# Two banks instead of three for the scores of an attention loop, and banks of their own for the projections

## The chip, the cores and the metric

One Trainium2 chip, 8 NeuronCores, one program on each. The time is that of the slowest core, from the device's own clock, in microseconds. TensorE multiplies matrices into PSUM, ScalarE does activations such as exp, VectorE does elementwise work and reductions, GpSimd and SyncE issue DMAs here. PSUM has 8 banks per core, each of 512 fp32 columns.

## The reference

One layer: layer norm, causal attention with 16 heads of 64, and a gated feed-forward network, joined by a product.

```python
xn = _layernorm(x, axis=-1)                     # x: 4 x 4096 x 1024
q = split_heads(xn @ Wq) + pos ; k = split_heads(xn @ Wk) + pos
v = split_heads(xn @ Wv)
scores = einsum('bhqd,bhkd->bhqk', q, k) * 1024 ** -0.5   # causal mask
s = (softmax(scores) @ v) @ Wo
g = silu(ffn(xn))                               # int32 weights / 127, hidden 3072
x = x + s * g
```

## The kernel before

Two cores share a batch element: each owns 2048 of the 4096 query rows, as four blocks of 512 (QBS), and computes all keys and values for itself. In order of time a core normalises its own rows, runs the feed-forward network and spills its result, normalises all 4096 rows while it projects Q, runs the attention (the stage here), and at last multiplies by Wo and adds up.

The attention loops over 8 pairs of heads (NP), and in a pair over 4 query blocks j, which meet 8, 16, 24 and 32 chunks of 128 keys (ext). A chunk c goes through this chain:

- scores (L839): two matmuls, one per head, of 512 columns each, into the two-bank PSUM tile SC2[c % 3];
- exp (L853): one ScalarE activation of 128 x 1024 from SC2 into the bf16 buffer expb[c % 3];
- mask (L866): for the last 8 chunks of a block two VectorE multiplies in place, one per head;
- AV (L885): two matmuls with the values, which add up in AVps over all chunks of the block. The values have a column of ones, so row 64 of AVps is the sum for the normalisation. Both AV matmuls of a chunk wait for the later of the two mask multiplies.

All engines run their queues in order, and the program writes the order out: scores of chunk c, then AV of chunk c-2. The wait for a free SC2 tile is the exp of chunk c-3, that for a free expb buffer the AV of chunk c-3.

Between a block's last AV and its normalisation stands a part of the next pair's projections, `kv_phase(p + 1, j)`: for j = 0 and 1 each half of K (8 groups of eight 512-column matmuls in all, L711, VectorE adds the position at L719), for j = 1 also eight one-row sums of squares (L732 multiply, L739 matmul, L745 reduce) for a bound on the scores, for j = 2 and 3 each 16 chunks of V (eight 128-column matmuls, L773, copied by VectorE at L781), for j = 3 also the table of exp biases (L806, L815). All of these use SC2[0..2] in turn. The last pair has no such part; the first pair's four parts run ahead of the loop.

The normalisation: ScalarE takes Ln and exp of the sums (L908, L915), two matmuls with a row of ones (L922) spread them over 64 partitions into the two halves of SC2[0], VectorE copies these to sRS (L931) and multiplies AVps by them (L939) into the result. The scores of the next block's chunk 0 go into SC2[0] and wait for L931; the AV of its chunk 0 waits for L939, which reads AVps.

PSUM in this stage: SC2 three times two banks, AVps two banks, 8 in all.

Of the kernel before, what the change touches and what calls it, by code (L numbers as in the profile page):

```python
# [9 lines left out]
F32 = mybir.dt.float32  # L10
# [3 lines left out]
ALU = mybir.AluOpType  # L14
# [158 lines left out]
def build_program(cfg):  # L173
# [40 lines left out]
    with ExitStack() as top:  # L214
# [12 lines left out]
        BIG0 = e(nc.sbuf_tensor("BIG0", [128, big0c], BF16))  # L227
        b5set = 2 * S + 2 * KVC * 130 + 4 * EC * 128 + 3 * 2 * QBS + 512 + QBS
        big1c = max(NHC * E, b5set)
# [14 lines left out]
        o = 0  # L244
# [7 lines left out]
        o += 4 * EC * 128  # L252
        expb = [BIG1[:, o + i * 2 * QBS: o + (i + 1) * 2 * QBS] for i in range(3)]
        o += 3 * 2 * QBS
        sSQ = BIG1[:, o:o + 512]
# [107 lines left out]
        with ExitStack() as phb0:  # L363
# [178 lines left out]
            with ExitStack() as phc:  # L542
# [114 lines left out]
                with ExitStack() as ph5:  # L657
# [5 lines left out]
                    SC2 = [p5(nc.psum_tensor(f"SC2_{i}", [128, 2 * QBS], F32))  # L663
                           for i in range(3)]
                    AVps = [p5(nc.psum_tensor(f"AVps{i}", [65, QBS], F32))
                            for i in range(2)]

                    ttri = P.op("SY", ld(sTRI[:], d["tri"]),
# [3 lines left out]
                              bm_free=[None, None],  # L672
                              sc2=[None, None, None],
                              av_free=[None, None],
                              expb_free=[tok_f2T] * 3,
                              sl_free=[None] * 4, bm_tok=[None, None],
# [6 lines left out]
                    def kv_phase(p, phase):  # L683
# [14 lines left out]
                        if phase in (0, 1):  # L698
                            kgr = (range(0, NKG - NKG // 2) if phase == 0
                                   else range(NKG - NKG // 2, NKG))  # L700
                            for kg in kgr:
                                bi = kg % 3
                                bank = SC2[bi]
                                last = None
                                for ec in range(EC):
                                    last = P.op(
                                        "T", lambda t, o=bank[:, 0:KW],
                                        l=Wsl[par][:, ec, :],
                                        r=xn_kv[:, ec, kg * KW:(kg + 1) * KW],
                                        st_=(ec == 0), sp=(ec == EC - 1):  # L710
                                        t.matmul(o, l, r, start=st_, stop=sp),  # L711
                                        waits=[kv["twv"], tok_xnkv,
                                               st["sc2"][bi], tok_b4V],
                                        inc="sT" if ec == EC - 1 else None)
# [7 lines left out]
                                st["sc2"][bi] = tev  # L722
                                kv["lastk"] = last
                                kv["ktok"] = tev
                        if phase == 1:
# [3 lines left out]
                            for kg in range(NKG):  # L729
                                tsq = P.op("V", lambda v, o=sSQ[:, 0:KW],  # L730
                                           a=Kp[par][:, kg * KW:(kg + 1) * KW]:
                                           v.tensor_tensor(o, a, a, ALU.mult),  # L732
                                           waits=[st["sc2"][kg % 3],
                                                  st["sq5_free"], kv["ktok"]],
                                           inc="sV")
                                bi = kg % 3
                                tmm = P.op("T", lambda t, bi=bi,
                                           o=SC2[bi][0:1, 0:KW]:
                                           t.matmul(o, sONE[:], sSQ[:, 0:KW],  # L739
# [5 lines left out]
                                           v.reduce_max(sMK[0:1, col:col + 1],  # L745
                                                        SC2[bi][0:1, 0:KW],
                                                        axis=AX.X),
                                           waits=[tmm, rm_tok], inc="sV")
                                st["sc2"][bi] = trd
                                if kg == 0:  # L750
# [9 lines left out]
                        if phase in (2, 3):  # L760
                            crange = (range(0, KVC - KVC // 2) if phase == 2
                                      else range(KVC - KVC // 2, KVC))
                            for c in crange:
                                bi = c % 3
                                bank = SC2[bi]
                                last = None
                                for ec in range(EC):
                                    last = P.op(
                                        "T", lambda t, o=bank[:, 0:128],
                                        l=xn_kv[:, ec, c * 128:(c + 1) * 128],  # L770
                                        r=Wsl[2 + par][:, ec, :],
                                        st_=(ec == 0), sp=(ec == EC - 1):
                                        t.matmul(o, l, r, start=st_, stop=sp),  # L773
                                        waits=[kv["twv"], tok_xnkv,
                                               st["sc2"][bi]],
                                        inc="sT" if ec == EC - 1 else None)
# [6 lines left out]
                                           inc="sV")  # L783
                                st["sc2"][bi] = tev
                                if c == KVC - 1:
                                    st["sl_free"][2 + par] = last
                                kv["lastv"] = tev
                        if phase == 3:
# [14 lines left out]
                            for j in range(4):  # L803
                                lastb = P.op(
                                    "T", lambda t, j=j:
                                    t.matmul(SC2[0][:, j:j + 1], sOR[0:1, :],  # L806
                                             sBSB[0:1, j:j + 1],
                                             start=True, stop=True),
                                    waits=[t3, tok_consts, st["sc2"][0]],
                                    inc="sT" if j == 3 else None)  # L810
                            bm_tok = None
                            for j in range(4):
# [4 lines left out]
                                        sWL[:, j * KVC:(j + 1) * KVC],  # L817
                                        SC2[0][:, j:j + 1], None, ALU.add),
# [4 lines left out]
                            st["sc2"][0] = bm_tok  # L823

                    def attention(p):
                        par = p % 2
                        for j in range(4):
# [4 lines left out]
                            def emit_sc(c):  # L832
                                bi = c % 3
                                lm = None
# [39 lines left out]
                            def emit_av(c):  # L874
                                bi = c % 3
                                lm = None
# [18 lines left out]
                            for c in range(ext):  # L895
                                emit_sc(c)
                                if c >= 2:
                                    emit_av(c - 2)
                            for c in range(max(0, ext - 2), ext):
                                emit_av(c)  # L900
# [5 lines left out]
                            for h in range(2):  # L906
# [14 lines left out]
                                    "T", lambda t, h=h, rp=rp:  # L921
                                    t.matmul(SC2[0][0:64, h * QBS:(h + 1) * QBS],  # L922
                                             sOR[0:1, 0:64], sRCP[rp + h][0:1, :],
                                             start=True, stop=True),
                                    waits=[tl2, tok_consts, st["sc2"][0]],
                                    inc="sT" if h == 1 else None)
                                st["rcp_free"][rp + h] = tbc[h]
                            for h in range(2):
                                tcp[h] = P.op(
                                    "V", lambda v, h=h:  # L930
                                    v.tensor_copy(sRS[h * 64:(h + 1) * 64, :],  # L931
                                                  SC2[0][0:64,
                                                         h * QBS:(h + 1) * QBS]),
                                    waits=[tbc[1], st["rs_free"]], inc="sV")
                            st["sc2"][0] = tcp[1]
                            for h in range(2):
# [128 lines left out]
```

How the kernel before makes its waits and increments, by code:

```python
            def body(eng):  # L152
                hw = self.hw[qn]
                for fn, waits, inc, amt in ops:
                    for (sn, val) in waits:
                        if val > hw.get(sn, 0):
                            eng.wait_ge(self.sems[sn][0], val)
                            hw[sn] = val
                    ins = fn(eng)
                    if inc is not None:
                        ins.then_inc(self.sems[inc][0], amt)
```

## Time and profile before

| what | value |
|---|---|
| median of 3 runs | 2523.07 us (2522.22 to 2526.29) |
| profiled execution | 2523.05 us |
| its span, slowest core (core 4) | 2521.4 us |
| the other cores' spans | 2513.1 to 2521.3 us |
| mean granted TensorE clock, by core | 0.852 to 0.857 |
| busy share of the span: TensorE matmuls, ScalarE, VectorE | 68%, 37%, 33% |

A busy share is a mean over stages with different limits, so the stages are read one by one. In the rows below L853 is line 853 of the kernel; names such as SC and BIG leave out buffer numbers (BIG holds K, V and the expb buffers). PE is TensorE's matmul, PEld its weight load, ACT is ScalarE, DVE VectorE. A row of a time line joins the instructions of one line that follow each other; [idle before <-releaser] tells how long the engine had waited and for whom. A duration covers an instruction's full latency, so two that follow each other can overlap by a little.

### The profile page before, as it was taken

The numbers are of one execution on the slowest core, as the hardware profiler recorded it, in microseconds if no ns is written. First come the engines' busy times: TensorE is split into PE (matmuls) and PEld (weight loads), VectorE is DVE, ScalarE is ACT, GpSimd is POOL, SyncE is SP. The second block draws the span as 40 slices with busy tenths as digits, with TensorE's granted clock in tenths as the row PEclk, the third lists the DMA queues.
The fourth block names the chain that finished last, engine by engine and source line by source line (L and its number), as shares of the span: only waits on it lengthen the run. The fifth ranks groups of instructions, "written<-read, shape, count | busy, mean of one in ns | idle before, by whom it ended". The sixth has DMA issues, their size and how long they took to land. (4 is left out here: it accounts for less than half of the span.)

```text
span 2521.4 us, 26171 instructions; the slowest of 8 cores (2513.1 to 2521.4 us)
## 1 busy us (share of the span) xinstructions
PE 1716.9 (68%) x9002; PEld 701.7 (28%) x9088; DVE 833.5 (33%) x1746; ACT 933.1 (37%) x1125; POOL 87.4 (3%) x135
## 2 busy tenths in 40 slices
PE   1178988889981244447687777868768687777853
PEld 0134444444430111114133231322313233221221
DVE  4533333330005544434323332232333323322133
ACT  3311111111003311111475565746656476467500
POOL 0011101000000000000000000000000000000000
PEclk9999999999995566777798797988989789888876
DMA  2253433320115211120000000000000000010154
GB/s 77 61 60 41 48 38 47 42 26 34 50 57 110 75 42 42 42 34 9 4 1 6 3 5 5 1 9 1 5 5 5 1 1 1 1 34 1 58 179 164
DMA packets 75136, 89.87 MB, mean 36 GB/s; under 512 B 52994, under 2 KB 53122, under 8 KB 74882
## 3 DMA queue, kind: packets, MB, share of 16 engines
q0 software_dynamic: 62768, 45.62, 11.6%
q1 hardware_dynamic: 12242, 42.57, 5.3%
q8 instruction: 78, 1.28, 0.2%
q14 instruction: 48, 0.39, 0.1%
HBM read 100.24 MB, written 16.78 MB: 46 GB/s over the span
## 5 line engine op out<-in xcount | busy, mean ns | idle before, releaser
L853 ACT ACTIVATE BIG<-SC,sBM 128x1024 bf16<-128x1024 f32 x640 | 658.3, 1154 | 394.8 <-PE SC L839 320.4
L885 PE MATMUL AVps<-BIG 128*65 128x512 bf16 x1280 | 431.7, 422 | 105.5 <-DVE BIG L866 56.6
L839 PE MATMUL SC<-BIG 64*128 64x512 bf16 x1280 | 274.6, 445 | 53.3 <-DVE BIG L931 52.3
L866 DVE TENSOR_TENSOR BIG<-BIG,sTRI 128x512 bf16<-128x512 bf16 x256 | 97.5, 422 | 596.9 <-ACT BIG L853 596.9
L485 ACT ACTIVATE sSG<-Gps 128x512 bf16<-128x512 f32 x96 | 57.3, 597 | 378.6 <-PE Gps L471 378.6
L471 PE MATMUL Gps<-RA,wgT 128*128 128x512 bf16 x752 | 194.9, 404 | 1.3 <-issue 0.6
L885 PEld LDWEIGHTS AVps<-BIG 128*65 128x65 bf16 x1280 | 97.3, 114 | 316.0 <-issue 315.8
L481 PE MATMUL Ups<-RA,wuT 128*128 128x512 bf16 x744 | 180.5, 381 | 1.3
L347 PE MATMUL Tpsb<-sID,BIG 128*128 128x128 bf16 x256 | 32.4, 306 | 200.2 <-DVE BIG L332 200.2
L525 PE MATMUL Dps<-BIG 128*128 128x512 bf16 x752 | 165.1, 379 | 2.2 <-PEq L164 1.4
L490 DVE TENSOR_TENSOR BIG<-sSG,Ups 128x512 bf16<-128x512 bf16 x96 | 66.0, 688 | 282.9 <-PE Ups L481 278.9
L839 PEld LDWEIGHTS SC<-BIG 64*128 64x128 bf16 x1280 | 63.1, 96 | 337.1 <-issue 336.3
L773 PE MATMUL SC<-BIG 128*128 128x128 bf16 x2048 | 119.6, 221 | 0.0
L711 PE MATMUL SC<-BIG 128*128 128x512 bf16 x496 | 111.6, 383 | 11.5 <-DMA BIG<-Wv 10.5
L773 PEld LDWEIGHTS SC<-BIG 128*128 128x128 bf16 x2048 | 117.9, 99 | 4.1 <-issue 0.7
L1007 PE MATMUL OPs<-BIG,RA 128*128 128x512 bf16 x250 | 76.4, 473 | 40.6 <-DVE ot L1024 36.0
L471 PEld LDWEIGHTS Gps<-RA,wgT 128*128 128x128 bf16 x768 | 77.6, 102 | 94.2 <-issue 16.2
L739 PE MATMUL SC<-BIG,sONE 128*1 128x512 bf16 x64 | 35.3, 551 | 100.4 <-DVE BIG L732 100.4
L481 PEld LDWEIGHTS Ups<-RA,wuT 128*128 128x128 bf16 x768 | 76.1, 99 | 94.6 <-issue 7.3
L322 ACT ACTIVATE sLN<-sLN,sCV 128x1 f32<-128x1 f32 x48 | 14.1, 294 | 237.2 <-DVE sLN L319 237.2
L525 PEld LDWEIGHTS Dps<-BIG 128*128 128x128 bf16 x768 | 75.1, 98 | 92.2 <-issue 1.8
L781 DVE CAST BIG<-SC 128x128 bf16<-128x128 f32 x256 | 75.3, 295 | 57.2 <-PE SC L773 53.3
(79 smaller groups left out, 1292.6 us busy)
## 6 DMA issues: line engine op xcount, KB each, us to landing
xstA<-x_q SPq DMA_DIRECT2D x32, 512.0 KB, 4.6
xstb<-x_kv SPq DMA_DIRECT2D x32, 512.0 KB, 3.7
g_spill<-xstA POOLq DMA_DIRECT2D x16, 512.0 KB, 2.9
gt<-g_spill POOLq DMA_DIRECT2D x16, 512.0 KB, 6.3
out<-ot SPq DMA_DIRECT2D x16, 512.0 KB, 3.0
wgc<-wg POOLq DMA_DIRECT2D x24, 256.0 KB, 4.5
wuc<-wu POOLq DMA_DIRECT2D x24, 256.0 KB, 5.2
wdc<-wd POOLq DMA_DIRECT2D x24, 256.0 KB, 6.3
```

What stands on the lines that cost most here:

```text
L471: t.matmul(o, l, r, start=st, stop=sp),
L481: t.matmul(o, l, r, start=st, stop=sp),
L490: v.tensor_tensor(o, a, b, ALU.mult),
L525: t.matmul(o, l, r, start=st, stop=sp),
L711: t.matmul(o, l, r, start=st_, stop=sp),
L773: t.matmul(o, l, r, start=st_, stop=sp),
L781: v.tensor_copy(o, i_),
L839: t.matmul(SC2[bi][:, h * QBS:(h + 1) * QBS], Kp[par][h * 64:(h + 1) * 64, c * 128:(c + 1) * 128], Q_all[h * 64:(h + 1) * 64, p, j * QBS:( ...
L853: s.activation(expb[bi], SC2[bi][:], AF.Exp, scale=cfg.SM, bias=sBM[par][:, col:col + 1]),
L866: v.tensor_tensor(expb[bi][:, h * QBS:(h + 1) * QBS], expb[bi][:, h * QBS:(h + 1) * QBS], sTRI[:, r * QBS:(r + 1) * QBS], ALU.mult),
L885: t.matmul(AVps[h][:], Vaug[par][:, c, h, :], expb[bi][:, h * QBS:(h + 1) * QBS], start=st_, stop=sp),
L1007: t.matmul(OPs[op][:, ew * EW:(ew + 1) * EW], AO[:, rc, q2 * 128:(q2 + 1) * 128], Wo_sb[:, rc, ew * EW:(ew + 1) * EW], start=st_, stop=sp),
```

## The change

SC2 and expb get two buffers instead of three. The two PSUM banks that this frees become KVp, two tiles of one bank, which the projections, the sums of squares, the bias table and the normalisation's broadcast now use in turn; the scores no longer share a bank with these. In the chunk loop the AV of chunk c-2 is issued ahead of the scores of chunk c instead of behind them. The broadcast for head h goes into KVp[h], and the scores of the next block don't wait for L931 any more.

```diff
-        b5set = 2 * S + 2 * KVC * 130 + 4 * EC * 128 + 3 * 2 * QBS + 512 + QBS
+        b5set = 2 * S + 2 * KVC * 130 + 4 * EC * 128 + 2 * 2 * QBS + 512 + QBS
...
-        expb = [BIG1[:, o + i * 2 * QBS: o + (i + 1) * 2 * QBS] for i in range(3)]
-        o += 3 * 2 * QBS
+        expb = [BIG1[:, o + i * 2 * QBS: o + (i + 1) * 2 * QBS] for i in range(2)]
+        o += 2 * 2 * QBS
...
                     SC2 = [p5(nc.psum_tensor(f"SC2_{i}", [128, 2 * QBS], F32))
-                           for i in range(3)]
+                           for i in range(2)]
...
+                    KVp = [p5(nc.psum_tensor(f"KVp{i}", [128, KW], F32))
+                           for i in range(2)]
...
-                                bi = kg % 3
-                                bank = SC2[bi]
+                                bi = kg % 2
+                                bank = KVp[bi]
...
-                                bi = c % 3
-                                bank = SC2[bi]
+                                bi = c % 2
+                                bank = KVp[bi]
...
                             def emit_sc(c):
-                                bi = c % 3
+                                bi = c % 2
...
                             def emit_av(c):
-                                bi = c % 3
+                                bi = c % 2
...
                             for c in range(ext):
-                                emit_sc(c)
                                 if c >= 2:
                                     emit_av(c - 2)
+                                emit_sc(c)
...
-                                    t.matmul(SC2[0][0:64, h * QBS:(h + 1) * QBS],
+                                    t.matmul(KVp[h][0:64, 0:QBS],
                                              sOR[0:1, 0:64], sRCP[rp + h][0:1, :],
                                              start=True, stop=True),
-                                    waits=[tl2, tok_consts, st["sc2"][0]],
+                                    waits=[tl2, tok_consts, st["kvb"][h]],
...
-                            st["sc2"][0] = tcp[1]
+                            st["kvb"][0] = tcp[1]
+                            st["kvb"][1] = tcp[1]
```

The other edits replace SC2 and its tokens by KVp and its tokens in the sums of squares and the bias table.

## Rows read from the trace of the kernel before

**Rows 1.** The page's table of engines, the whole span

```profile
PE 1716.9 (68%) x9002; PEld 701.7 (28%) x9088; DVE 833.5 (33%) x1746; ACT 933.1 (37%) x1125; POOL 87.4 (3%) x135
```

**Rows 2.** Busy time by stage (with instructions), then granted clock, DMA share, GB/s

```profile
1181.00:2374.00 1193.00, 905.59 (x4930) 317.08 (x4942) 365.22 (x888) 733.63 (x769) 9.62 (x11) 0.86 0.04 5
1509.90:1513.30 3.40, 0.82 (x6) 0.27 (x7) 2.73 (x4) 1.34 (x2) 0.00 (x0) 1.00 0.00 0
1513.30:1516.70 3.40, 3.38 (x9) 0.83 (x10) 0.00 (x0) 2.98 (x4) 0.00 (x0) 0.50 0.02 5
1523.60:1530.40 6.80, 4.62 (x20) 1.32 (x20) 3.04 (x8) 5.24 (x6) 0.00 (x0) 1.00 0.00 0
```

**Rows 3.** Groups of instructions, 1181 to 2374 us: busy, mean ns, idle before

```profile
L853 ACT ACTIVATE BIG<-SC,sBM 128x1024 bf16<-128x1024 f32 x640 | 658.3, 1154 | 394.8 <-PE SC L839 320.4 <-DVE RA L939 73.0 <-issue 0.4
...
L839 PE MATMUL SC<-BIG 64*128 64x512 bf16 x1276 | 273.8, 444 | 52.3 <-DVE BIG L931 52.3
...
L781 DVE CAST BIG<-SC 128x128 bf16<-128x128 f32 x224 | 65.9, 295 | 50.2 <-PE SC L773 46.8
```

**Rows 4.** Time line of a block's start: start, us, idle before

```profile
1509.16 0.59 PE L922 MATMUL SC<-sRCP,sOR 1*64 1x512 bf16 x2 [0.94 <-DVE BIG L719]
1509.92 1.40 DVE L931 CAST BIG<-SC 64x512 bf16<-64x512 f32 x2 [0.91 <-PE SC L922]
1511.42 1.40 DVE L939 TENSOR_TENSOR RA<-AVps,BIG 64x512 bf16<-64x512 f32 x2
1511.47 0.82 PE L839 MATMUL SC<-BIG 64*128 64x512 bf16 x6 [1.72 <-DVE BIG L931]
1511.96 4.15 ACT L853 ACTIVATE BIG<-SC,sBM 128x1024 bf16<-128x1024 f32 x4 [8.04 <-PE SC L839]
...
1513.32 1.03 PE L885 MATMUL AVps<-BIG 128*65 128x512 bf16 x2 [1.03 <-ACT BIG L853]
```

**Rows 5.** Time line of plain chunks at full clock

```profile
1516.53 12.32 ACT L853 ACTIVATE BIG<-SC,sBM 128x1024 bf16<-128x1024 f32 x12 [0.42 <-PE SC L839]
...
1521.57 2.13 ACT L853 ACTIVATE BIG<-SC,sBM 128x1024 bf16<-128x1024 f32 x2
1522.85 0.59 PE L885 MATMUL AVps<-BIG 128*65 128x512 bf16 x2
1523.37 0.39 PE L839 MATMUL SC<-BIG 64*128 64x512 bf16 x2
...
1523.85 0.59 PE L885 MATMUL AVps<-BIG 128*65 128x512 bf16 x2
```

**Rows 6.** Time line of chunks at half clock

```profile
1561.55 0.61 PE L839 MATMUL SC<-BIG 64*128 64x512 bf16 x2
1562.09 1.06 PE L885 MATMUL AVps<-BIG 128*65 128x512 bf16 x2
1562.26 1.11 ACT L853 ACTIVATE BIG<-SC,sBM 128x1024 bf16<-128x1024 f32 x1 [0.42 <-PE SC L839]
...
1563.09 0.61 PE L839 MATMUL SC<-BIG 64*128 64x512 bf16 x2
```

**Rows 7.** Time line of the first masked chunks of a block

```profile
1524.56 2.16 ACT L853 ACTIVATE BIG<-SC,sBM 128x1024 bf16<-128x1024 f32 x2
...
1525.82 0.76 DVE L866 TENSOR_TENSOR BIG<-BIG,sTRI 128x512 bf16<-128x512 bf16 x2 [12.99 <-ACT BIG L853]
...
1526.72 0.59 PE L885 MATMUL AVps<-BIG 128*65 128x512 bf16 x2 [0.96 <-DVE BIG L866]
```

**Rows 8.** Instructions of L853 in a first block, 1490.3 to 1500 us

```profile
L853 ACT ACTIVATE BIG<-SC,sBM x8: 1106/1113/1115, 1490.6 to 1498.6; 128x1024 bf16<-128x1024 f32 x8
```

**Rows 9.** Time line of a V projection, TensorE, then VectorE

```profile
1584.85 7.31 PE L773 MATMUL SC<-BIG 128*128 128x128 bf16 x128
...
1585.56 0.74 DVE L781 CAST BIG<-SC 128x128 bf16<-128x128 f32 x2 [1.29 <-PE SC L773]
```

**Rows 10.** Time line, the end of the one-row squares

```profile
1554.52 0.68 DVE L745 TENSOR_REDUCE sMK<-SC 1x1 f32<-1x512 f32 x1 [0.90 <-PE SC L739]
```

More of the change, by code:

```diff
@@ L672, in build_program @@
                               bm_free=[None, None],
-                              sc2=[None, None, None],
+                              sc2=[None, None],
+                              kvb=[None, None],
                               av_free=[None, None],
-                              expb_free=[tok_f2T] * 3,
+                              expb_free=[tok_f2T] * 2,
                               sl_free=[None] * 4, bm_tok=[None, None],
@@ L712, in kv_phase @@
                                         waits=[kv["twv"], tok_xnkv,
-                                               st["sc2"][bi], tok_b4V],
+                                               st["kvb"][bi], tok_b4V],
                                         inc="sT" if ec == EC - 1 else None)
@@ L721, in kv_phase @@
                                            inc="sV")
-                                st["sc2"][bi] = tev
+                                st["kvb"][bi] = tev
                                 kv["lastk"] = last
@@ L732, in kv_phase @@
                                            v.tensor_tensor(o, a, a, ALU.mult),
-                                           waits=[st["sc2"][kg % 3],
+                                           waits=[st["kvb"][kg % 2],
                                                   st["sq5_free"], kv["ktok"]],
                                            inc="sV")
-                                bi = kg % 3
+                                bi = kg % 2
                                 tmm = P.op("T", lambda t, bi=bi,
-                                           o=SC2[bi][0:1, 0:KW]:
+                                           o=KVp[bi][0:1, 0:KW]:
                                            t.matmul(o, sONE[:], sSQ[:, 0:KW],
@@ L745, in kv_phase @@
                                            v.reduce_max(sMK[0:1, col:col + 1],
-                                                        SC2[bi][0:1, 0:KW],
+                                                        KVp[bi][0:1, 0:KW],
                                                         axis=AX.X),
                                            waits=[tmm, rm_tok], inc="sV")
-                                st["sc2"][bi] = trd
+                                st["kvb"][bi] = trd
                                 if kg == 0:
@@ L774, in kv_phase @@
                                         waits=[kv["twv"], tok_xnkv,
-                                               st["sc2"][bi]],
+                                               st["kvb"][bi]],
                                         inc="sT" if ec == EC - 1 else None)
@@ L783, in kv_phase @@
                                            inc="sV")
-                                st["sc2"][bi] = tev
+                                st["kvb"][bi] = tev
                                 if c == KVC - 1:
@@ L805, in kv_phase @@
                                     "T", lambda t, j=j:
-                                    t.matmul(SC2[0][:, j:j + 1], sOR[0:1, :],
+                                    t.matmul(KVp[0][:, j:j + 1], sOR[0:1, :],
                                              sBSB[0:1, j:j + 1],
                                              start=True, stop=True),
-                                    waits=[t3, tok_consts, st["sc2"][0]],
+                                    waits=[t3, tok_consts, st["kvb"][0]],
                                     inc="sT" if j == 3 else None)
@@ L817, in kv_phase @@
                                         sWL[:, j * KVC:(j + 1) * KVC],
-                                        SC2[0][:, j:j + 1], None, ALU.add),
+                                        KVp[0][:, j:j + 1], None, ALU.add),
                                     waits=[lastb, tok_consts,
@@ L822, in kv_phase @@
                             st["bm_tok"][par] = bm_tok
-                            st["sc2"][0] = bm_tok
+                            st["kvb"][0] = bm_tok
                     def attention(p):
@@ L931, in attention @@
                                     v.tensor_copy(sRS[h * 64:(h + 1) * 64, :],
-                                                  SC2[0][0:64,
-                                                         h * QBS:(h + 1) * QBS]),
+                                                  KVp[h][0:64, 0:QBS]),
                                     waits=[tbc[1], st["rs_free"]], inc="sV")
-                            st["sc2"][0] = tcp[1]
+                            st["kvb"][0] = tcp[1]
+                            st["kvb"][1] = tcp[1]
                             for h in range(2):
```

## The prediction

> **What bounds the kernel now.** I first read the table of engines [rows 1]: no engine is full over the span, so the share says little, and the stages have to be taken apart. The change touches only the stage from 1181 to 2374 us (attention, with the K and V projections of the next head pair between its blocks) and the short projection of the first pair ahead of it; the stage table [rows 2] gives it 1193 us. The grouped rows of that stage [rows 3] show 640 exponentials on ScalarE with two scores' matmuls (L839; 1276 of 1280 are recorded) and two AV matmuls (L885) to each, and two waits worth noting: the scores' matmul (L839) waits 52 us for the copy of the normalisation (L931), and ScalarE waits 320 us for scores, nearly all of that while projections run between the blocks.
>
> Inside a block there are two regimes, to be read in the time lines. At full clock the AV pair starts every 1.00 us (1522.85, then 1523.85) [rows 5], and twelve exponentials take 12.32 us, so (12.32 - 1.11) / 11 = 1.02 each, the last one's lateness included: ScalarE sets the pace. At half clock, after the pause at the block's start, the step is 1563.09 - 1561.55 = 1.54 us [rows 6] and TensorE sets it. In the masked last eight chunks the step is still 1.00, with TensorE busy only 4.62 of 6.80 us and VectorE working [rows 2, 7]: the two-step delay of AV and the third bank hide the mask.
>
> **The loop that the change makes.** Today chunk c reuses the bank and the expb buffer of c-3, and its scores stand in TensorE's queue ahead of AV(c-2). After the change it reuses those of c-2, and stands behind AV(c-2). So exp(c) can start only after this chain, every piece from a row:
>
> - exp itself 1.11 us [rows 6].
> - exp end to AV start: 1521.57 + 2.13 = 1523.70, AV at 1523.85: 0.15 [rows 5].
> - AV pair start to scores start: 1523.37 - 1522.85 = 0.52, and the scores pair 0.39 [rows 5].
> - scores end to exp start: 1561.55 + 0.61 = 1562.16, exp at 1562.26: 0.10 [rows 6].
>
> The sum is 2.27 us for a return to the same buffer, with two buffers 1.135 us per chunk against 1.00: **+0.13 us per plain chunk**. At half clock the chain is 1.11 + 0.15 + 1.00 (1562.09 to 1563.09, the AV pair) + 0.61 + 0.10 = 2.97 [rows 6], so 1.49 per chunk, below the 1.54 that TensorE takes anyway: no cost there.
>
> In a masked chunk AV waits for the mask: two exps end at 1524.56 + 2.16 = 1526.72, so the first of them one step of 1.00 earlier, at 1525.72, and the mask starts at 1525.82 (0.10); its two multiplies take 0.76, and 1525.82 + 0.76 = 1526.58 to AV at 1526.72 (0.14) [rows 7]. The chain is 1.11 + 0.10 + 0.76 + 0.14 + 0.52 + 0.39 + 0.10 = 3.12, so 1.56 per chunk. With three buffers the same chain gave 1.04, which the slack of the queue nearly swallowed; with two it can't.
>
> **The sum.**
>
> - Plain chunks. A block of 8, 16, 24, 32 chunks has 0, 8, 16, 24 plain ones. About the first five starts of a block fall in the half-clock part [rows 4, 6], and the second masked chunk still comes at the plain rate, so 4, 12, 20 steps are dearer: 36 per pair, 288 in all, x 0.13 = **+38**.
> - Masked chunks of the 24 longer blocks. From the second to the eighth masked exponential there are three returns of 3.12 = 9.4 us, against 6 steps of 1.00 and 0.2 to 0.3 of lateness, 6.25: +3.1 per block, x 24 = **+75**.
> - The 8 first blocks (all masked, and at half clock for most of their length). Today exp 0 to exp 7 take 8.0 us from start to start [rows 8], and exp 0 comes 2.8 after the first L922 matmul, as in [rows 4]: 10.8 from that matmul. After: exp 0 and 1 early, exp 2 at about 4.6 (below), then exps 4 and 6 one chain each behind it and exp 7 1.0 to 1.5 behind 6. At full clock 4.35 + 2 x 3.12 + 1.0 = 11.6, at half clock (1.11 + 0.10 + 0.76 + 0.14 + 1.00 + 0.61 + 0.10 = 3.82 a chain) 4.75 + 7.6 + 1.5 = 13.9: +0.8 to +3.1. TensorE starts such a block at half clock and then gets fewer matmuls per microsecond than now, so I lean to the upper half, +2 x 8 = **+16** (bounds 6 and 25). If such a block ends at half clock, the K projection behind it starts there; a stretch as long as today's at half clock (3.40 us [rows 2]) does half of its work, so 1.7 x 7 = 12 at most; I take **+4** (bounds 0 and 12).
> - V projection, 32 chunks per pair, 256 with the first pair, now 2 banks instead of 3. 128 matmuls take 7.31 us, 0.45 per chunk of eight, with no gap [rows 9]. The first copy starts 1585.56 - 1584.85 = 0.71 after the chunk's first matmul and takes 0.29 (L781) [rows 3], and TensorE needs some 0.15 to react (as to an exp): 1.15 for a return to the bank, 0.575 per chunk with two. +0.13 x 256 = **+33**. With three banks the return was 3 x 0.45 = 1.34 away, so it was hidden. Bounds: 0 and 33.
> - K projection: eight matmuls of 512 columns. Its copy starts well within the next group (two groups are four times longer than two V chunks), so nothing. The one-row squares (L732, L739, L745) are a serial chain through one SBUF buffer already; nothing. But in phase 1 the second broadcast matmul (L922) now waits for the last reduce of its own bank, which ends at 1554.52 + 0.68 = 1555.20 [rows 10], while today the copies L931 start at 1555.43; with reaction 0.14, matmul 0.6 and 0.1 they start near 1556.0: +0.6 x 7 = **+4**.
> - Block start, the one place with a gain. Today, counted from the L922 matmul at 1509.16: copies L931 from 0.76, multiplies L939 from 2.26, scores from 2.31, exp 0 at 2.80, AV(0) at 4.16, the third exp near 4.8 [rows 4]. After, scores 0 and 1 go out at once, exp 0 at about 0.7, exp 1 at 1.7. But AV(0) must not overwrite what L939 still reads, and two copies and two multiplies, 1.40 + 1.40 us on VectorE, end at about 3.45; AV(0, h=1) goes at 3.6, scores 2 come behind it in the queue, and exp 2 starts at 4.35 (full clock) to 4.75 (half). So of 2.1 us won on exp 0 only 0.05 to 0.45 are left by exp 2, and as the prefetch is now one chunk shorter, by exp 5 it is 9.3 against 8.8 at half clock (0.5 lost) and 7.7 at full (1.1 won). The pause of TensorE is no longer, so part of the blocks may keep full clock. Mean -0.3, x 24 = **-7** (bounds -26 and +12).
> - The 2 KB saved in SBUF and the shifted addresses: nothing; no row shows a use for the space.
>
> Together 38 + 75 + 16 + 4 + 33 + 4 - 7 = +163 us. The profiled execution took 2523.05 us, equal to the median of 2523.07, so **2686 us**.
>
> **The Trainium skill.** The stage's gaps repeat at each chunk. "Perfetto Trace Analysis", section Optimization Strategy, says of such consistent bubbles that they can mean too few SBUF or PSUM buffers; today's trace, with the AV pair at every 1.00 us, has hardly any, and by that rule new ones would be a cost of the change, of the same sign as my sum. "TensorE: Matmul & The Clock Gate", section A second HAM failure mode, reports a kernel whose cycling through PSUM banks gave such short pauses that the clock swung between its two levels; it speaks against this change, and is the second rival below.
>
> **Rivals.**
>
> 1. The V projection's return is hidden after all (the copy releases earlier than I read): without that term 2653. For it: my reaction time there is taken from another instruction. Against: the piece-by-piece chain is 0.25 us over what two chunks take. Chance 0.10.
> 2. The clock falls. In the masked stretch TensorE is busy 4.62 of 6.80 us and the granted clock is 1.00 (2.4 GHz); in the pause of a block's start it is busy 0.82 of 3.40 us, and the clock is 0.50 (1.2 GHz) right after [rows 2]. After the change the masked stretch has a pair of each kind, 0.59 + 0.39, in 1.56 us, 63%, near the 68% that kept full clock, so I expect it to stay. If it fell, the masked chain would be 3.82, 72 chains x 0.70 = 50, and the projections behind 21 blocks would start at half clock, up to 1.7 each = 36: 2772. Chance 0.12. Of this the Trainium skill warns in the section on a second HAM failure mode named above; the chance is taken from rows 2 alone.
> 3. The other side, faster: the wait of 52 us at L839 for L931 is gone, and the two-buffer return is not what ScalarE waits for. That would be 2523 - 52 = 2471. It decides where the return takes less than two exponential steps, 2.00 us; I read 2.27 and 3.12, and VectorE's 2.8 us hold AV(0) besides. Chance 0.03.
> 4. No change, because the early scores pay for the longer return: it would need the gain of 2.1 us per block to survive and the masked loss of 3.1 to be a third smaller. Chance 0.01.
>
> My forecast has the other 0.74, its own range by its bounds 2650 to 2725. The 8-in-10 range takes in the first rival and part of the second: 2637 to 2755. A change under 0.2% is about what runs of this kernel can't tell from none (they spread by 4 us). Faster 0.03, same 0.01, slower 0.96.
>
> **What would show it.** In plain chunks the exponentials step at 1.13 us instead of 1.00, and ScalarE's idle time before L853 is put down to the scores' matmul in each chunk; in masked chunks they come at 1.56 on average. The wait of L839 for L931 is gone, and one of AV (L885) for L939 appears. V chunks step at 0.575 us with waits of L773 for L781, which has none today. The prediction is wrong if the exponentials still step at 1.00 in plain chunks, or if the granted clock drops inside the masked stretches.

## Result and profile after

The changed kernel takes 2653.14 us (median of 9 runs) against 2523.31 us of the kernel before (10 runs): ratio 1.0513, 95% interval 1.0502 to 1.0525, slower by 130 us. Ratios and intervals leave out the executions in which the cores of one die ran longer at a lower clock, and for run 7, whose profiled execution was close to that on cores 6 and 7, the table below takes cores 0 to 3. The forecast was 2686 with a range of 2637 to 2755. The profiled execution took 2655.11 us, its slowest core (core 3) 2653.3 us from first to last instruction; the granted clock is 0.856 to 0.861 by core, about as before.

First the groups of instructions of the changed kernel from 1176 to 2510 us, in the columns of [rows 3]; lines have moved by three.

```profile
L856 ACT ACTIVATE BIG<-SC,sBM 128x1024 bf16<-128x1024 f32 x640 | 690.3, 1114 | 490.0 <-PE SC L842 484.8 <-issue 0.3
L888 PE MATMUL AVps<-BIG 128*65 128x512 bf16 x1280 | 438.0, 422 | 245.1 <-DVE BIG L869 94.1 <-ACT BIG L856 74.7 <-DVE RA L942 55.5
L842 PE MATMUL SC<-BIG 64*128 64x512 bf16 x1280 | 271.5, 430 | 0.0
L776 PE MATMUL KVp<-BIG 128*128 128x128 bf16 x1825 | 124.5, 223 | 9.3
```

The scores' matmul waits for nobody now (52.3 us before, [rows 3]), but the waits elsewhere have grown: ScalarE waits 490 us ahead of its exponentials instead of 394.8, and AV waits for the mask, for exp, and 55.5 us for L942, which did not hold it before.

Next the time line of plain chunks at full clock, with ScalarE's rows and two of TensorE's (start, us).

```profile
1556.76 2.12 ACT L856 ACTIVATE BIG<-SC,sBM 128x1024 bf16<-128x1024 f32 x2 [0.15 <-PE SC L842]
1558.03 0.59 PE L888 MATMUL AVps<-BIG 128*65 128x512 bf16 x2 [0.36 <-ACT BIG L856]
1558.55 0.39 PE L842 MATMUL SC<-BIG 64*128 64x512 bf16 x2
1559.04 2.12 ACT L856 ACTIVATE BIG<-SC,sBM 128x1024 bf16<-128x1024 f32 x2 [0.15 <-PE SC L842]
1561.32 2.12 ACT L856 ACTIVATE BIG<-SC,sBM 128x1024 bf16<-128x1024 f32 x2 [0.15 <-PE SC L842]
```

The exponentials come in pairs, and a pair comes every 1561.32 - 1559.04 = 2.28 us, 1.14 per chunk against 1.00 in [rows 5] (2.27 and 1.99 us for two chunks, as a mean over the plain chunks behind the first seven exponentials of all longer blocks and cores). The chain can be walked along: the first exp of the pair at 1556.76 ends 1.12 later, at 1557.88, AV starts at 1558.03 (0.15), the scores at 1558.55 (0.52), end at 1558.94 (0.39), and exp starts at 1559.04 (0.10).

The masked end of the same block, all engines:

```profile
1563.59 2.12 ACT L856 ACTIVATE BIG<-SC,sBM 128x1024 bf16<-128x1024 f32 x2 [0.15 <-PE SC L842]
...
1564.81 0.76 DVE L869 TENSOR_TENSOR BIG<-BIG,sTRI 128x512 bf16<-128x512 bf16 x2 [14.46 <-ACT BIG L856]
...
1565.72 0.59 PE L888 MATMUL AVps<-BIG 128*65 128x512 bf16 x2 [1.22 <-DVE BIG L869]
...
1566.74 2.12 ACT L856 ACTIVATE BIG<-SC,sBM 128x1024 bf16<-128x1024 f32 x2 [1.02 <-PE SC L842]
```

One return through the mask takes 1566.74 - 1563.59 = 3.15 us, as worked out (3.12). But there is only one of them: this pair of exponentials and the next are the four masked ones. The block has 4 masked chunks, not 8. (DGC is 512 / 128 = 4. The page of the kernel before says it too: 256 instructions of L866, two to a chunk, make 128 chunks, four to each of 32 blocks.) The text ahead of the prediction and the prediction itself have this wrong.

The start of that block:

```profile
1545.89 0.40 PE L925 MATMUL KVp<-sRCP,sOR 1*64 1x512 bf16 x1
...
1546.90 0.37 PE L925 MATMUL KVp<-sRCP,sOR 1*64 1x512 bf16 x1 [0.62 <-DVE BIG L722]
1547.21 0.60 PE L842 MATMUL SC<-BIG 64*128 64x512 bf16 x4
1547.45 1.40 DVE L934 CAST BIG<-KVp 64x512 bf16<-64x512 f32 x2 [0.69 <-PE KVp L925]
1547.70 2.12 ACT L856 ACTIVATE BIG<-SC,sBM 128x1024 bf16<-128x1024 f32 x2 [7.52 <-PE SC L842]
1548.95 1.40 DVE L942 TENSOR_TENSOR RA<-AVps,BIG 64x512 bf16<-64x512 f32 x2
...
1550.50 0.43 PE L888 MATMUL AVps<-BIG 128*65 128x512 bf16 x1 [0.34 <-DVE RA L942]
1550.86 0.61 PE L842 MATMUL SC<-BIG 64*128 64x512 bf16 x2
...
1551.58 1.12 ACT L856 ACTIVATE BIG<-SC,sBM 128x1024 bf16<-128x1024 f32 x1 [1.75 <-PE SC L842]
```

The two broadcast matmuls no longer follow each other (the second waits for its own bank), so I count from the start of VectorE's copies. Exp 0 starts 1547.70 - 1547.45 = 0.25 us after it, against 1511.96 - 1509.92 = 2.04 in [rows 4]. But exp 2 comes at 1551.58, 4.13 after it, against 1513.97 - 1509.92 = 4.05 before (two steps of 1.00 behind exp 0): AV(0) waits for VectorE's second multiply, and the scores of chunk 2 stand behind it. Nothing of the early start is left by then.

The same stretches by busy time and clock, in the columns of [rows 2]:

```profile
1547.20:1550.80 3.60, 1.29 (x7) 0.33 (x6) 2.74 (x4) 2.12 (x2) 0.00 (x0) 0.98 0.00 0
1550.80:1554.20 3.40, 3.40 (x11) 0.69 (x10) 0.00 (x0) 2.21 (x2) 0.00 (x0) 0.51 0.02 5
1554.90:1564.50 9.60, 7.70 (x35) 1.97 (x34) 0.00 (x0) 8.98 (x9) 0.00 (x0) 1.00 0.00 0
1564.50:1570.20 5.70, 2.75 (x12) 0.85 (x13) 3.04 (x8) 3.34 (x4) 0.00 (x0) 1.00 0.00 0
```

TensorE pauses at the block's start and then runs at half clock (1.2 GHz, 0.51), as before. In the plain part (80% busy) and the masked part (48%) it keeps 2.4 GHz. So it is in all the longer blocks of all cores: no half clock from the eighth exponential on, neither before nor after the change, and in both kernels some half clock in every block's start.

At last the copies of a V part, two banks in turn:

```profile
1514.53 0.29 DVE L784 CAST BIG<-KVp 128x128 bf16<-128x128 f32 x1 [0.41 <-PE KVp L776]
1514.97 0.29 DVE L784 CAST BIG<-KVp 128x128 bf16<-128x128 f32 x1 [0.15 <-PE KVp L776]
1515.68 0.30 DVE L784 CAST BIG<-KVp 128x128 bf16<-128x128 f32 x1 [0.41 <-PE KVp L776]
```

Two chunks take 1515.68 - 1514.53 = 1.15 us, 0.575 each; with three banks 16 of them took 7.31 [rows 9].

**Where the 131 us went.** From the starts of the 640 exponentials on each core, mean of the eight cores, as differences to the kernel before in us (total: the span). "In blocks" is first to last exponential start of the eight blocks of each j; "between" is from there to the next block's first, named by the block in front. The kernels of the experiments are explained below.

| kernel | before the first | in blocks j = 0, 1, 2, 3 | between, behind j = 0, 1, 2, 3 | tail | total |
|---|---|---|---|---|---|
| changed | +2.5 | +24.0, +35.6, +37.0, +51.2 | -14.3, -7.4, -1.1, +3.2 | +0.3 | +130.9 |
| order only | -2.6 | +16.9, +28.0, +31.3, +40.8 | +3.0, -0.1, +2.1, +0.7 | -4.0 | +116.0 |
| three expb, old order | +1.5 | +5.6, +9.3, +2.5, +6.4 | -16.1, -10.7, -3.4, +1.8 | -5.4 | -8.7 |
| changed, late scores (run 7) | +0.4 | +16.6, +27.3, +31.2, +40.7 | +2.9, +3.6, +14.8, +17.1 | +2.3 | +156.7 |
| V on two banks | +2.2 | +1.3, +0.8, +0.2, -4.5 | +0.9, 0.0, +9.1, +15.9 | -6.0 | +19.8 |
| changed, normalisation in the middle | +1.5 | +16.0, +17.8, +30.3, +30.2 | -14.9, -14.3, +21.0, +19.9 | -6.3 | +101.3 |
| combined (run 8) | -0.9 | +8.0, +5.1, +3.2, +5.4 | -16.2, -10.0, -14.1, -10.7 | -5.0 | -35.1 |
| combined, normalisation in the middle | -0.1 | +4.3, -4.0, -0.9, -8.3 | -19.1, -13.2, -17.0, -13.2 | -4.9 | -76.4 |

The blocks lose 148 us, the time between them gains 20 net. The tail is not part of the change. Its -4 to -6 in some runs has no cause that the runs show; two kernels profiled on the same chip (runs 7 and 10) differ in it by more than that.

### The profile page after: what moved, and what is told of

Same layout as the page of the kernel before. It is cut to its first block and busy times, and to the rows that moved or that the text cites. A ratio compares the mean times of both kernels' runs of the same rounds, so it can differ in the third digit from the quotient of the medians.

```text
span 2653.3 us, 26245 instructions; the slowest of 8 cores (2643.0 to 2653.3 us)
## 1 busy us (share of the span) xinstructions
PE 1759.7 (66%) x9088; PEld 706.1 (27%) x9088; DVE 833.8 (31%) x1746; ACT 965.9 (36%) x1125; POOL 87.5 (3%) x135
## 5 line engine op out<-in xcount | busy, mean ns | idle before, releaser
L856 ACT ACTIVATE BIG<-SC,sBM 128x1024 bf16<-128x1024 f32 x640 | 690.3, 1114 | 490.0 <-PE SC L842 484.8
L888 PE MATMUL AVps<-BIG 128*65 128x512 bf16 x1280 | 438.0, 422 | 245.1 <-DVE BIG L869 94.1
L776 PE MATMUL KVp<-BIG 128*128 128x128 bf16 x2048 | 140.2, 223 | 10.6
L776 PEld LDWEIGHTS KVp<-BIG 128*128 128x128 bf16 x2048 | 122.7, 100 | 31.0 <-issue 28.0
L714 PE MATMUL KVp<-BIG 128*128 128x512 bf16 x512 | 120.0, 395 | 8.8 <-DMA BIG<-Wv 8.8
L784 DVE CAST BIG<-KVp 128x128 bf16<-128x128 f32 x256 | 75.3, 294 | 89.0 <-PE KVp L776 86.3
L471 PEld LDWEIGHTS Gps<-RA,wgT 128*128 128x128 bf16 x768 | 77.7, 103 | 94.3 <-issue 16.2
L742 PE MATMUL KVp<-BIG,sONE 128*1 128x512 bf16 x64 | 34.4, 537 | 100.4 <-DVE BIG L735 100.4
L322 ACT ACTIVATE sLN<-sLN,sCV 128x1 f32<-128x1 f32 x48 | 14.3, 297 | 235.7 <-DVE sLN L319 235.7
```

The source lines that it names most:

```text
L471: t.matmul(o, l, r, start=st, stop=sp),
L784: v.tensor_copy(o, i_),
L856: s.activation(expb[bi], SC2[bi][:], AF.Exp, scale=cfg.SM, bias=sBM[par][:, col:col + 1]),
L888: t.matmul(AVps[h][:], Vaug[par][:, c, h, :], expb[bi][:, h * QBS:(h + 1) * QBS], start=st_, stop=sp),
```

## Experiments

Theory A: the return to a buffer runs through TensorE's queue, exp(c-2), AV(c-2), scores(c), exp(c), and the order of issue makes it that long. Theory B: the number of buffers does.

**1. The order alone**, in the kernel before:

```diff
                             for c in range(ext):
-                                emit_sc(c)
                                 if c >= 2:
                                     emit_av(c - 2)
+                                emit_sc(c)
```

> The kernel before with one edit: AV(c-2) issued ahead of the scores of chunk c; three score tiles, three expb buffers and the shared banks stay. Theory A (the chain runs through TensorE's queue, whatever the number of buffers): the scores of chunk c stand behind AV(c-2), which waits for exp(c-2), so a return takes 2.27 us in plain chunks and 3.1 in masked ones. There are 4 masked chunks in a block, not the 8 that the prediction assumed. Within the blocks +0.13 x about 48 x 8 = 50 plus about 0.9 x 32 masked = 29, and one more scores-less start; with no change of the V projection and no early scores: 2600 us, between 2585 and 2625. Theory B (the third buffers are what hid the chain; order alone is harmless): 2523 to 2530.

Measured: 2640.71 us, ratio 1.0482 (1.0466 to 1.0498), +121 us. Three tiles and three expb buffers did not help at all: theory B falls. Its plain chunks on ScalarE, one pair to a row:

```profile
1553.37 2.12 ACT L853 ACTIVATE BIG<-SC,sBM 128x1024 bf16<-128x1024 f32 x2 [0.15 <-PE SC L839]
1555.65 2.12 ACT L853 ACTIVATE BIG<-SC,sBM 128x1024 bf16<-128x1024 f32 x2 [0.15 <-PE SC L839]
```

2.28 us a pair, the number of the changed kernel. My expectation, 2600, was 41 us too low, and the value lies 16 us above its range. The start of a block shows the missing part:

```profile
1543.46 2.12 ACT L853 ACTIVATE BIG<-SC,sBM 128x1024 bf16<-128x1024 f32 x2 [9.48 <-PE SC L839]
1544.82 1.03 PE L885 MATMUL AVps<-BIG 128*65 128x512 bf16 x2 [1.25 <-ACT BIG L853]
1545.79 0.61 PE L839 MATMUL SC<-BIG 64*128 64x512 bf16 x2
1546.50 1.11 ACT L853 ACTIVATE BIG<-SC,sBM 128x1024 bf16<-128x1024 f32 x1 [0.92 <-PE SC L839]
```

Exp 0 at 1543.46, exp 2 at 1546.50, 3.04 later instead of 2.0: the scores of chunk 2, which went out at once before, stand behind AV(0), which waits for exp 0. Over all blocks and cores exp 2 follows exp 0 by 3.03 us on average, against 2.01. That is 1.02 x 32 = 33 us that I had not counted.

**2. Three expb buffers, AV still first**, in the changed kernel (`expb[c % 3]` for exp, mask and AV).

> The changed kernel with three expb buffers again; two score tiles, AV first and the banks of their own stay. Theory A: the same chain through the queue, so no change against the changed kernel, 2648 to 2658. Theory B (exp waits for a free expb buffer): the loss of the blocks comes back, 2570 or less.

Measured: 2649.34 us, ratio 1.0507 (1.0488 to 1.0526) against 1.0513 of the changed kernel. No effect, as theory A has it: with AV ahead of the scores the third buffer can't be used.

**3. Three expb buffers and the old order**, two score tiles and KVp kept:

```diff
-        expb = [BIG1[:, o + i * 2 * QBS: o + (i + 1) * 2 * QBS] for i in range(2)]
+        expb = [BIG1[:, o + i * 2 * QBS: o + (i + 1) * 2 * QBS] for i in range(3)]
...
                             for c in range(ext):
+                                emit_sc(c)
                                 if c >= 2:
                                     emit_av(c - 2)
-                                emit_sc(c)
```

> The changed kernel with three expb buffers and the old order, scores of chunk c ahead of AV(c-2); two score tiles and the projections' own banks stay. Theory A: the return to a score tile is exp 1.11 + 0.15 + scores 0.39 + 0.10 = 1.75 us, under the 2.00 of two exponentials, so plain chunks step at 1.00 again; masked ones as before. What is left of the change: V projection +33 to +36, tail of phase 1 +4, early scores -1.0 to -1.5 per block x 31 = -31 to -46: 2510 to 2535 us. Theory B (two score tiles are too few in any order): 2600 or more.

Measured: 2521.19 us, ratio 0.9997 (0.9985 to 1.0009). The whole loss is gone with two score tiles. ScalarE's row of a longer block shows the step, (20.56 - 1.11) / 19 = 1.02 us, masked chunks included:

```profile
1564.29 20.56 ACT L856 ACTIVATE BIG<-SC,sBM 128x1024 bf16<-128x1024 f32 x20 [0.42 <-PE SC L842]
```

This is a balance and not nothing: the V projection still pays for its two banks (run 5), and the early scores give about as much back.

**4. The old order with two expb buffers**: the scores of chunk c, AV(c-2), and only then exp(c), which waits for AV(c-2):

```diff
                             for c in range(ext):
+                                emit_sc(c)
                                 if c >= 2:
                                     emit_av(c - 2)
-                                emit_sc(c)
+                                emit_exp(c)
```

> The changed kernel with the scores of chunk c ahead of AV(c-2) in TensorE's queue, and still two expb buffers, so that exp(c) waits for AV(c-2). If only the order mattered this would be as good as the run with three expb buffers and the old order, 2515 to 2530. By the chain: exp 1.11 + 0.15 + scores 0.31 + AV pair 0.59 + 0.10 = 2.26 us in plain chunks, as with AV first; in masked ones 1.11 + 0.10 + 0.76 + 0.14 + 0.59 + 0.10 = 2.80 instead of 3.13, as the scores run beside the mask: 0.3 less per block, and the early scores of chunk 2 are out before AV(0): 2630 us, between 2610 and 2650.

Measured: 2634.35 us, ratio 1.0443 (1.0426 to 1.0460). So it is not the order only: either of the two, AV first or two expb buffers, puts AV into the loop from exp to exp, and each alone does most of the harm of both. On the time line of this kernel the wait has changed its name, and a pair takes 2.30 us:

```profile
1552.36 2.12 ACT L862 ACTIVATE BIG<-SC,sBM 128x1024 bf16<-128x1024 f32 x2 [0.18 <-PE AVps L894]
...
1554.66 2.12 ACT L862 ACTIVATE BIG<-SC,sBM 128x1024 bf16<-128x1024 f32 x2 [0.18 <-PE AVps L894]
```

The four kernels with two score tiles and KVp, and the two with three tiles, side by side. The times in us are means over all blocks (for the plain and masked chunks: the longer ones) of the eight cores, from the starts of the exponentials; a return through the mask is the first masked exponential to the third.

| kernel | order | expb | ratio | two plain chunks | return through the mask | exp 0 to exp 2 |
|---|---|---|---|---|---|---|
| before | scores first | 3 | 1 | 1.99 | 1.99 | 2.01 |
| run 1 | AV first | 3 | 1.0482 | 2.27 | 3.14 | 3.03 |
| run 3 | scores first | 3 | 0.9997 | 1.99 | 1.99 | 2.01 |
| run 2 | AV first | 3 | 1.0507 | 2.27 | 3.14 | 3.85 |
| run 4 | scores first | 2 | 1.0443 | 2.31 | 2.81 | 3.30 |
| changed | AV first | 2 | 1.0513 | 2.27 | 3.14 | 3.86 |

Against run 3, AV first alone costs 5.1% of the time before, two expb buffers alone 4.5%, both together 5.2%: the two do not add up, because both put the same AV into the same loop.

**5. The V projection on two of three tiles**, in the kernel before (`bi = c % 2` in its loop only).

> The kernel before with one edit: the V projection uses two of the three score tiles in turn. My reading: a return to a bank takes 1.15 us, so 0.575 per chunk against 0.45, +0.13 x 256 = +33 us: 2556, between 2548 and 2562. Rival (the copy is hidden, the loss of the change is all in the attention loop): 2523 to 2526.

Measured: 2546.22 us, ratio 1.0103 (1.0087 to 1.0120), +26 us. In the table of differences it stands behind j = 2 and 3, where the V projections are. Its copies come as in the changed kernel:

```profile
1594.92 0.29 DVE L781 CAST BIG<-SC 128x128 bf16<-128x128 f32 x1 [0.42 <-PE SC L773]
1595.37 0.29 DVE L781 CAST BIG<-SC 128x128 bf16<-128x128 f32 x1 [0.15 <-PE SC L773]
1596.08 0.30 DVE L781 CAST BIG<-SC 128x128 bf16<-128x128 f32 x1 [0.41 <-PE SC L773]
```

**6. The V projection by fours**, in the changed kernel: four chunks of 128 columns fill one bank of KVp and are copied by one instruction.

```diff
-                                bi = c % 2
+                                bi = (c // 4) % 2
                                 bank = KVp[bi]
+                                vo = (c % 4) * 128
...
-                                        "T", lambda t, o=bank[:, 0:128],
+                                        "T", lambda t, o=bank[:, vo:vo + 128],
...
+                                if c % 4 < 3:
+                                    continue
                                 tev = P.op("V", lambda v,
-                                           o=Vaug[par][:, c, :, 0:64],
+                                           o=Vaug[par][:, c - 3:c + 1, :, 0:64],
```

> The changed kernel; in the V projection four chunks of 128 columns share one bank of KVp and are copied by one VectorE instruction of 512 columns, so that a return to a bank comes after 3.6 us. If the V chunks' wait for the bank is 26 to 33 us of the loss, as the run with two banks in the kernel before says: 2653 - 30 = 2623, between 2615 and 2632. If in the changed kernel it is hidden or larger, outside of that.

Measured: 2623.84 us, ratio 1.0398 (1.0381 to 1.0416). Against 1.0513 that is 29 us, in line with run 5.

**7. The late scores put back**, in the changed kernel:

```diff
                             st["kvb"][1] = tcp[1]
+                            st["sc2"][0] = tcp[1]
```

> The changed kernel with one wait put back: the scores of a block's chunk 0 wait for the copies of the normalisation again, as in the kernel before. If the early scores are a small gain in the changed kernel, as the sum of the parts says (order alone +121, V on two banks +27, together 148, against +130 measured): 2653 + 17 = 2670, between 2660 and 2680. If they gain nothing there, because AV(0) waits for VectorE anyway: 2653 to 2656.

Measured: 2681.66 us, ratio 1.0643 (1.0588 to 1.0699), 28 us by the medians. The early scores are a gain also here. The interval is wide, and the value lies just above what I expected. The table of differences shows how the change adds up with this gain taken out: the blocks lose 116 us, as with the order alone (117), and the time behind j = 2 and 3, where the V projections are, 32. The early scores then take 58 us off the time between the blocks, of which the blocks give 32 back, because exp 2 has to wait for AV(0).

**8. All three repairs**: runs 3 and 6 together.

> Three expb buffers, scores ahead of AV, two score tiles, the projections' own banks, and the V projection by fours: what is left of the change is then the early scores of a block alone. Expected 2520 - 27 = 2493 against 2520 before, between 2485 and 2500 (ratio 0.989). If the early scores are worth nothing: 2520.

Measured: 2486.96 us, ratio 0.9859 (0.9843 to 0.9876). What is left of the change, banks apart and early scores, gains 1.4%. The V projection by fours was not tried in the kernel before, so a share of its own in this gain is not excluded; by the table of differences the time behind the V parts (j = 2 and 3, -14.1 and -10.7) falls no more than that behind the K parts (-16.2 and -10.0).

**9. The normalisation in the middle of the projections**, in the kernel of run 8. The Ln, exp, broadcast, copies and multiplies of a block are one function now; the projections call it after their second K group or eighth V chunk, and the broadcast uses score tile 0.

```diff
-                                kv_phase(p + 1, j)
+                                kv_phase(p + 1, j, mid=norm)
...
+                                if mid is not None and kg == kgr[1]:
+                                    mid()
...
+                                if mid is not None and c == crange[7]:
+                                    mid()
```

> The combined kernel, and the normalisation of a block is issued in the middle of the projections behind it (after two of four K groups, or after 8 of 16 V chunks) into score tile 0 instead of at their end, so that AVps is free when the next block starts. If VectorE's 2.8 us of copies and multiplies is what holds AV(0) and with it the half-clock stretch of each block's start: some 3 to 4 us per block behind a K or V part, 28 of them, so 2493 - 100 = 2393, between 2370 and 2420. If the half clock comes from elsewhere, or the third to fifth exps are late for another reason: 2450 or more.

Measured: 2446.59 us, ratio 0.9696 (0.9682 to 0.9711), the fastest of all; 40 us less than run 8, not the 100 I expected, and between the ranges of both readings. ScalarE's rows of two blocks of it, behind K groups without and with the sums of squares:

```profile
1489.52 16.30 ACT L864 ACTIVATE BIG<-SC,sBM 128x1024 bf16<-128x1024 f32 x16 [5.37 <-PE SC L850]
...
1532.64 3.12 ACT L864 ACTIVATE BIG<-SC,sBM 128x1024 bf16<-128x1024 f32 x3 [22.61 <-PE SC L850]
1536.15 1.11 ACT L864 ACTIVATE BIG<-SC,sBM 128x1024 bf16<-128x1024 f32 x1 [0.39 <-PE SC L850]
1537.68 1.11 ACT L864 ACTIVATE BIG<-SC,sBM 128x1024 bf16<-128x1024 f32 x1 [0.42 <-PE SC L850]
```

The first block runs all its 16 exponentials without a wait, (16.30 - 1.11) / 15 = 1.01 each: the half-clock start is gone with the pause. The second still steps at 1.53 at its start. Busy time and clock of the K groups in front of the first block, of that block, and of the sums of squares in front of the second, in the columns of [rows 2]:

```profile
1484.00:1489.40 5.40, 5.40 (x27) 1.99 (x25) 4.17 (x8) 0.15 (x1) 0.00 (x0) 1.00 0.00 0
1489.40:1506.00 16.60, 13.74 (x62) 3.82 (x58) 2.88 (x8) 16.29 (x16) 0.00 (x0) 1.00 0.01 1
1512.00:1532.50 20.50, 7.95 (x26) 1.94 (x24) 12.49 (x29) 0.00 (x0) 0.87 (x1) 0.65 0.13 13
```

TensorE comes out of full work into the first block and out of sparse work at a low clock into the second. It is so on every core: of the 28 blocks that have a projection in front, the 14 behind the first half of K or of V keep 1.00 throughout, and the 14 behind the sums of squares or the bias table start at half clock as before. The expectation had counted 28. From run 8 to run 9 the first kind wins 2.0 us each, with the time in front, the second 1.0.

**10. The same in the changed kernel.**

> The changed kernel, the normalisation of a block in the middle of the projections behind it, in score tile 0. In the combined kernel this was worth 40 us (2487 to 2447), as the blocks behind the K groups and behind the V parts of j = 2 lost their half-clock start. If the block start in the changed kernel is also held by VectorE's copies and multiplies, and by the clock that falls in that pause, the gain is at least as large, since with AV first the scores of chunk 2 stand behind AV(0): 2653 - 60 = 2593, between 2570 and 2615. If the loss of the changed kernel is in the steady steps alone, the start matters no more than there: 2613 or above.

Measured: 2629.32 us, ratio 1.0420 (1.0395 to 1.0445), 24 us less and not 60. By the number alone it is the second case of the expectation, that the starts matter little, and that reading would be wrong. By the table of differences the blocks themselves win 148 - 94 = 54 us, as much as hoped, but the time behind j = 2 and 3 grows by 22 and 17. The time line of such a V part shows the new wait:

```profile
1623.11 1.40 DVE L937 CAST BIG<-SC 64x512 bf16<-64x512 f32 x2 [0.25 <-PE SC L928]
1624.61 1.40 DVE L944 TENSOR_TENSOR RA<-AVps,BIG 64x512 bf16<-64x512 f32 x2
1626.04 0.49 DVE L786 CAST BIG<-KVp 128x128 bf16<-128x128 f32 x2
1626.48 4.70 PE L778 MATMUL KVp<-BIG 128*128 128x128 bf16 x48 [2.48 <-DVE BIG L786]
```

The 2.8 us of normalisation stand in VectorE's queue ahead of the V copies, and with single chunks in two banks TensorE waits 2.48 us for them. Run 9 has four chunks in a bank and doesn't.

## Why the prediction was right, and where a term was off

Direction, range and mechanism held; rivals 2, 3 and 4 did not come, and of rival 1 (V hidden) nothing. That the time came out at rival 1's 2653 is chance: runs 5 and 6 show that the V projection costs 26 to 29 us. The sum is less good than its miss of 33 us says, because one term was 50 too high and two were together 24 too low.

- *The loop.* Predicted 2.27 us a return, measured 2.27 to 2.28; masked 3.12, measured 3.14 to 3.15; at half clock no cost, measured 1.53 a chunk before and after. Runs 1 to 4 show that it is the loop and what is in it.
- *Plain and masked chunks.* This is where the sum went wrong: 8 masked chunks a block were assumed, from the program's text, and there are 4. With 4, the prediction's own prices give 48 plain steps per pair, 384 x 0.135 = 52, and one return per longer block, 3.12 - 2.25 = 0.87, x 24 = 21: 73 us in place of 38 + 75 = 113. A look at the count of L866 on the page would have shown it.

What each term came to can be read from the two traces, as sums over the blocks (mean of the eight cores; "copies" is the start of L931 or L934, exp 5 the sixth exponential of a block):

| term | forecast | measured, changed less before |
|---|---|---|
| plain chunks: exp 5 to the first masked one, 24 longer blocks | +38 | +46.6 |
| masked: from there to the last exponential, 24 blocks | +75 | +25.5 |
| first blocks: copies to the last exponential, 8 blocks | +16 | +11.5 |
| V projection: last exponential to copies behind j = 2 and 3; before the first exponential | +33 | +29.4; +2.5 |
| K projection at half clock: the same behind j = 0 | +4 | +0.3 |
| tail of phase 1: the same behind j = 1 | +4 | +6.4 |
| block start: copies to exp 5, 24 blocks | -7 | +8.3 |
| sum | +163 | +130.5 |

- *First blocks.* About +1.4 us each, where +2 was taken. They too have four plain and four masked chunks, so their sum rested on the same misreading, and that it came near is luck in part.
- *V projection.* +26 us in run 5, 29 in run 6. The step of 0.575 was exact; part of the V chunks ran at half clock, where the wait is hidden (a chunk takes 0.85 us there, by copies at 1510.81 and 1511.66 us).
- *K projection.* The mean of L714 is 390 ns over 448 matmuls, against 379 of L711 before, which is 4.9 us of busy time; up to the copies behind j = 0 only 0.3 us of it in all is left.
- *Block start.* The forecast of -7 (bounds -26 and +12) supposed that part of the blocks would keep full clock, as the pause is shorter. None does: every block starts at half clock, for which the prediction had 0.5 us lost by exp 5; measured are 8.3 / 24 = 0.35. This term had the wrong sign, within its bounds. Runs 9 and 10 move the normalisation and win time at the starts; they take away VectorE's wait and, in 14 blocks, the half clock at once, and how much each of the two is worth was not tested apart.

Of the Trainium skill two sections were weighed. What the section Optimization Strategy of "Perfetto Trace Analysis" says (bubbles that repeat can mean too few buffers) fits runs 4 and 5 and not runs 1 and 2, where the buffers were there and the order kept them from use. The clock that swings with PSUM cycling, of which the Trainium skill tells in "TensorE: Matmul & The Clock Gate", section A second HAM failure mode, does not show in the steady part of the loop: the granted clock stays 1.00 with TensorE 80% and 48% busy.

## What to carry to other kernels

Before a buffer is taken out of a pipeline, walk the loop from one use of it to the next with measured durations and divide by the number of buffers. Two score tiles were enough here (1.75 us a return, worked out, against 2.00 for two exponentials) as long as AV, which waits for mask and exp, was not part of the loop, and either of two small edits put it in. Work that frees a shared accumulator did best in the middle of the phase that hides it, with slack in the buffers of that phase (run 9 with it, run 10 without). Count the instructions on the page before multiplying by a number from the program's text.

## What the runs showed that I had not expected

Moving the normalisation off the block's start changed the clock too: in run 9 the 14 blocks per core that start right behind dense matmuls keep 2.4 GHz, and their first chunks take 1.01 us each; in the kernel before every block has a stretch at 1.2 GHz with steps of 1.53. And in the changed kernel TensorE kept 2.4 GHz in a stretch in which it was busy only 2.75 of 5.70 us, while 1.29 of 3.60 us at a block's start was followed by 1.2 GHz.
